# A graph-attention kernel: gather the first item's raw rows of x during the prologue and transform them in place

**Trace summary.** How to read it: one execution, slowest core, us unless ns; L and a number is a source line. 1 busy time by engine, 2 the same in 40 slices (tenths; PEclk the granted TensorE clock), 3 DMA queues, 4 the chain that set the end, 5 groups by cost and what they waited for, 6 DMA issues and landing times.

```text
span 2079.2 us, 64900 instructions
## 1 busy us (share of the span) xinstructions
PE 1902.6 (92%) x20434; PEld 1819.4 (88%) x20434; DVE 1896.7 (91%) x5698; ACT 1538.9 (74%) x3796; POOL 1490.6 (72%) x1578
## 2 busy tenths in 40 slices
PE   7589999999999999999999999999999999999996
PEld 6588899899889998989899889898999999899896
DVE  8589999999999999999999999999999999999995
ACT  4467777777777777777777777777777777777774
POOL 1477777777777777777777777777777777777770
PEclk9799999999999999999999999999999999999997
DMA  6533343433444444444444444444444443333430
GB/s 196 170 115 109 117 122 121 121 122 121 121 122 121 122 121 121 121 122 121 121 121 121 121 122 120 121 121 122 121 122 121 119 121 119 119 116 120 120 115 15
DMA packets 155973, 250.60 MB, mean 121 GB/s; under 512 B 51696, under 2 KB 116336, under 8 KB 155936
## 3 DMA queue, kind: packets, MB, share of 16 engines
q1 hardware_dynamic: 105920, 147.62, 23.1%
q0 software_dynamic: 50016, 102.53, 17.0%
HBM read 236.18 MB, written 13.83 MB: 120 GB/s over the span
## 4 chain that ended last, share of the span: by engine, by line
POOL 70%; issue 24%; DVE 2%; PE 1%; DMA 1%; POOLq 0%; ACT 0%; SPq 0%; DVEq 0%; ACTq 0%
POOL gx L459 70%; DMA px<-x_in 1%; PE pag L554 1%; DVE pf L842 0%; DVE pst L857 0%; DMA xl_tab<-pf 0%; DVE pmv L853 0%; POOLq L315 0%; POOLq L455 0%; PE pz L507 0%; DMA gx<-xl_tab,edg 0%; POOLq L469 0%; SPq L350 0%; PE pag L629 0%; PE pnd L571 0%
## 5 line engine op out<-in xcount | busy, mean ns | idle before, releaser
L459 POOL DMA_INDIRECT gx<-xl_tab,edg x1563 | 1482.9, 949 | 540.3 <-issue 540.3
L531 PE MATMUL pz<-w_e,ea 128*128 128x128 f32 x3126 | 560.1, 285 | 35.3 <-DMA gx<-xl_tab,edg 32.7
L531 PEld LDWEIGHTS pz<-w_e,ea 128*128 128x128 f32 x3126 | 443.8, 194 | 55.3 <-issue 52.5
L736 ACT ACTIVATE m<-m 128x1792 f32<-128x1792 bf16 x112 | 399.2, 3564 | 0.0
L681 ACT ACTIVATE zr<-pz 128x512 f32<-128x512 f32 (+1 forms) x447 | 241.1, 539 | 207.3 <-DVE pz L877 113.0
L554 PE MATMUL pag<-msg,m 128*128 128x136 f32 x3126 | 386.5, 282 | 1.6 <-DVE msg L1057 1.6
L554 PEld LDWEIGHTS pag<-msg,m 128*128 128x128 f32 x3126 | 374.7, 192 | 1.8 <-DVE msg L1057 1.8
L533 PE MATMUL pz<-gx,ident 128*128 128x128 f32 x1792 | 348.7, 277 | 0.0
L540 PE MATMUL pz<-xrw,mt 128*128 128x128 bf16 x4689 | 336.3, 220 | 0.0
L883 DVE SCALAR_TENSOR_TENSOR zl<-pz,zr 128x512 f32<-128x512 f32 (+1 forms) x447 | 274.6, 614 | 57.5 <-ACT zr L681 57.2
L540 PEld LDWEIGHTS pz<-xrw,mt 128*128 128x128 bf16 x4689 | 301.6, 98 | 5.4
(11 more groups left out here) (150 smaller groups left out, 2970.5 us busy)
## 6 DMA issues: line engine op xcount, KB each, us to landing
ea<-ea_t_in SPq DMA_DIRECT2D x112, 896.0 KB
gx<-xl_tab,edg POOLq DMA_INDIRECT x1563
xq<-x_in SPq DMA_DIRECT2D x112, 64.0 KB
xw<-x_in SPq DMA_DIRECT2D x112, 64.0 KB
out_rows<-ob SPq DMA_DIRECT2D x112, 64.0 KB
px<-x_in SPq DMA_DIRECT2D x33, 192.0 KB, 2.6
xl_tab<-pf SPq DMA_DIRECT2D x33, 192.0 KB, 2.2
drow<-dst_row_in SPq DMA_DIRECT2D x112, 56.0 KB
```

The source lines that it names most:

```text
L459: pool.indirect_dma_start(out=gx[:, j, c, :], out_offset=None, in_=xl_tab, in_offset=bass.IndirectOffsetOnAxis(ap=edg[:, j, 0, c:c + 1], a ...
L531: pe.matmul(pz[:, q % 2, k], ea[:, (j - 1) % 2, (c0 + k) * P:(c0 + k + 1) * P], w_e[:], start=k == 0, stop=False)
L736: nc.scalar.activation(m32[:, (j - 1) % UN], m16[:, (j - 1) % UN].rearrange("p n c -> p c n")[:, 0:CH], ACT.Copy).then_inc(a_m32, 1)
```

**Starting point.**

| | before |
|---|---|
| Median of three runs | 2080.03 us |
| Profiled execution: own time, span | 2080.92 us, 2079.2 us |
| PE busy | 1902.6 us (92%) |
| DVE busy | 1896.7 us (91%) |
| ACT busy | 1538.9 us (74%) |
| POOL busy | 1490.6 us (72%) |
| First gather begins, last gather begins | 72.7 us, 2030.7 us |
| Granted TensorE clock, mean | 0.985 |
| From 20 to 60 us: PE, DVE, ACT busy | 31.4, 38.9, 20.4 of 40 us |

**Computes.**

```python
h = layer_norm(x, ln1_w)
xl = (h @ lin_l_w.T + lin_l_b).reshape(n, 8, 16)
xr = (h @ lin_r_w.T + lin_r_b).reshape(n, 8, 16)
e = (edge_attr @ lin_edge_w.T).reshape(-1, 8, 16)
z = leaky_relu(xl[src] + xr[dst] + e, 0.2)
logits = einsum('ehc,hc->eh', z, att)
num = exp(logits - segment_max(logits, dst)[dst])
alpha = num / segment_sum(num, dst)[dst]
x1 = x + segment_sum(xl[src] * alpha[..., None], dst).reshape(n, d) + attn_bias
x2 = x1 + relu(layer_norm(x1, ln2_w) @ fc_w.T) @ proj_w.T
return layernorm(x + x2)
```

**Patch.** The 14 chunks of the first item are gathered from x, not from the table, as soon as its indices are loaded (at batch 12 of the prologue). Behind the 33 batches, five more parts (3, 3, 3, 3 and 2 chunks) send these rows through the same steps as a batch, and the result is written back into the slot. GpSimd's wait for the stored table moves from the first item to the second. The buffers for x become six, a load is issued when the batch six before is done, and stores are issued seven steps behind rather than five. The loop over the batches is unrolled on all engines.

```diff
 UP = 3
 BATCHES = 33
+RAW = 1
+PX = 6
+RAW_PARTS = [(c0, min(NB, CH - c0)) for c0 in range(0, CH, NB)]
+ALL_BATCHES = BATCHES + RAW * len(RAW_PARTS)
...
         more_i = sb("more_i", [P, 1], I32)
 
-        px = sb("px", [P, UP, NB, D])
-        rstd = sb("rstd", [P, BATCHES * NB])
+        px = sb("px", [P, PX, NB, D])
+        rstd = sb("rstd", [P, ALL_BATCHES * NB])
...
@@ -289,19 +293,27 @@
 
             return r * (per * UN // slots) + ((j - back) // slots + 1) * per
 
-        def batches(body, eng, depth, at_end=None):
-
-
-            for b in range(2 * UP):
-                body(b, b // UP, b % UP, 0, min(depth, b + 1))
-            with eng.Fori(2, BATCHES // UP) as t:
-                b0 = eng.snap(t * UP)
-                for s in range(UP):
-                    body(b0 + s, t, s, 0, depth)
-            if at_end:
-                at_end()
-            for s in range(depth - 1):
-                body(BATCHES + s, BATCHES // UP + s // UP, s % UP, s + 1, depth)
+        def batches(body, depth, total=ALL_BATCHES):
+
+            for b in range(total + depth - 1):
+                body(b, b // UP, b % UP, max(0, b - total + 1), min(depth, b + 1))
+
+        def raw_part(b):
+
+            if b < BATCHES:
+                return None
+            i, k = divmod(b - BATCHES, len(RAW_PARTS))
+            return (i,) + RAW_PARTS[k]
+
+        def rows_of(b):
+            part = raw_part(b)
+            return part[2] if part else NB
+
+        def wait_raw(eng, i, c0, m):
+
+            for q, (g0, n) in enumerate(GROUPS):
+                if c0 < g0 + n and g0 < c0 + m:
+                    eng.wait_ge(gathered[i][q], 16 * n)
 
         def group(w, q):
-            def xl_step(b, t, s, lo, hi):
-
-                if lo <= 5 < hi:
-                    k, at = (s - 5) % UP, t + (s - 5) // UP
-                    sp.wait_ge(p_add, b - 4)
-                    alone(sp, sp_passed)
-                    sp.dma_start(xlb[bass.ds(at, 1), k].rearrange("a p j d -> (a p) j d"), pf[:, k]).then_inc(xl_stored[k], 16)
-                if lo <= 0 < hi:
-                    if not (isinstance(b, int) and b < UP):
-                        sp.wait_ge(p_tr, b - (UP - 1))
-                        alone(sp, sp_passed)
-                        sp.wait_ge(p_bn, b - (UP - 1))
-                        alone(sp, sp_passed)
-                    load_rows(t, s)
-                    if isinstance(b, int) and b == UP:
-                        load_weights()
+            xb = x.rearrange("(b p j) d -> b p j d", p=P, j=NB)
+            xlb = xl_tab.rearrange("(b p j) d -> b p j d", p=P, j=NB)
+
+            def load_rows(b):
+
+                sp.dma_start(px[:, b % PX], xb[b]).then_inc(px_loaded[b % PX], 16)
 
             def load_edges(w, j):
 
@@ -364,13 +359,29 @@
                 sp.dma_start(edg[:, j], edges[:, bass.ds(g, 1)].rearrange("p a k c -> p (a k) c")).then_inc(idx_loaded[j], 16)
                 sp.dma_start(drow[0:CH * H, j, :], dst_row[bass.ds(g, 1)].rearrange("a c e -> (a c) e")).then_inc(idx_loaded[j], 16)
 
-            def first_edges():
-
-                sp.wait_ge(tables, 1)
-                load_edges(0, 0)
-
-            batches(xl_step, sp, 6, first_edges)
-            for w in range(1, UN):
+            def xl_step(b, t, s, lo, hi):
+
+                if lo <= 7 < hi:
+                    k = (b - 7) % UP
+                    sp.wait_ge(p_add, b - 6)
+                    alone(sp, sp_passed)
+                    sp.dma_start(xlb[b - 7], pf[:, k]).then_inc(xl_stored[k], 16)
+                if lo <= 0 < hi:
+                    if b >= PX:
+                        sp.wait_ge(p_tr, b - (PX - 1))
+                        alone(sp, sp_passed)
+                        sp.wait_ge(p_bn, b - (PX - 1))
+                        alone(sp, sp_passed)
+                    load_rows(b)
+                    if b == PX - 1:
+                        load_weights()
+                    if b == 2 * PX:
+                        sp.wait_ge(tables, 1)
+                        for w in range(RAW):
+                            load_edges(w, w)
+
+            batches(xl_step, 8, BATCHES)
+            for w in range(RAW, UN):
                 load_edges(w, w)
 
@@ -446,18 +457,19 @@
             nc.gpsimd.memset(accs[:, :, AW + H:AW + H + 1], 1.0).then_inc(consts, 1)
 
 
-            for s in range(UP):
-                pool.wait_ge(xl_stored[s], 16 * (BATCHES // UP))
-
             def gathers(w, j, r, groups=GROUPS):
                 pool.wait_ge(idx_loaded[j], in_slot(r, j, 0, UN, 32))
                 if not (isinstance(w, int) and w < UN):
                     pool.wait_ge(v_msg, done(w, UN))
+                rows = x if isinstance(w, int) and w < RAW else xl_tab
+                if isinstance(w, int) and w == RAW:
+                    for s in range(UP):
+                        pool.wait_ge(xl_stored[s], 16 * (BATCHES // UP))
                 alone(pool, pool_passed)
                 for q, (c0, m) in enumerate(groups):
                     for c in range(c0, c0 + m):
                         pool.indirect_dma_start(
-                            out=gx[:, j, c, :], out_offset=None, in_=xl_tab,
+                            out=gx[:, j, c, :], out_offset=None, in_=rows,
                             in_offset=bass.IndirectOffsetOnAxis(ap=edg[:, j, 0, c:c + 1], axis=0),
                         ).then_inc(gathered[j][q], 16)
 
@@ -498,24 +510,32 @@
 
                 if lo <= 2 < hi:
                     k = (s - 2) % UP
-                    if isinstance(b, int) and b == 2:
+                    if b == 2:
                         pe.wait_ge(centred, 1)
                     pe.wait_ge(p_ht, b - 1)
-                    if not (isinstance(b, int) and b < UP + 2):
+                    if b >= UP + 2:
                         pe.wait_ge(p_add, b - (UP + 1))
-                    for n in range(NB):
+                    m = rows_of(b - 2)
+                    for n in range(m):
                         ins = pe.matmul(p_out[k][:, n], pht[:, k, n * P:(n + 1) * P], w_lr[:, 0:D],
-                                        start=n == 0, stop=n == NB - 1)
+                                        start=n == 0, stop=n == m - 1)
                     ins.then_inc(p_mm, 1)
                 if lo <= 0 < hi:
-                    pe.wait_ge(px_loaded[s], t * 16 + 16)
-                    for n in range(NB):
-                        ins = pe.transpose(p_bank[s][:, n * P:(n + 1) * P], px[:, s, n], ident[:])
+                    part = raw_part(b)
+                    if part:
+                        i, c0, m = part
+                        wait_raw(pe, i, c0, m)
+                        for n in range(m):
+                            ins = pe.transpose(p_bank[s][:, n * P:(n + 1) * P], gx[:, i, c0 + n], ident[:])
+                    else:
+                        pe.wait_ge(px_loaded[b % PX], b // PX * 16 + 16)
+                        for n in range(NB):
+                            ins = pe.transpose(p_bank[s][:, n * P:(n + 1) * P], px[:, b % PX, n], ident[:])
                     ins.then_inc(p_tr, 1)
-                    if isinstance(b, int) and b in (0, 2, 3):
+                    if b in (0, 2, 3):
                         table_sums((0, 2, 3).index(b) + 1)
 
-            batches(p_step, pe, 3)
+            batches(p_step, 3)
             pe.wait_ge(scaled, 2)
             pe.wait_ge(consts, 11)
@@ -523,7 +543,7 @@
 
                 c0, n = groups[q]
                 if isinstance(w, int) and w == 1 and q < 2:
-                    pe.wait_ge(p_add, BATCHES)
+                    pe.wait_ge(p_add, ALL_BATCHES)
                 else:
                     pe.wait_ge(v_leak, group(w, q - 2))
                 pe.wait_ge(gathered[(j - 1) % UN][q], in_slot(r, j, 1, UN, 16 * GROUPS[q][1]) - 16 * (GROUPS[q][1] - n))
@@ -834,36 +856,45 @@
             def xl_step(b, t, s, lo, hi):
 
                 if lo <= 3 < hi:
-                    if not (isinstance(b, int) and b < 2 * UP):
+                    part = raw_part(b - 3)
+                    if not part and b >= 2 * UP:
                         dve.wait_ge(xl_stored[s], (t - 1) * 16)
                     dve.wait_ge(p_rstd, b - 2)
                     dve.wait_ge(p_mm, b - 2)
-                    for n in range(NB):
-                        ins = V.scalar_tensor_tensor(pf[:, s, n], p_out[s][:, n], rstd[:, bass.ds((b - 3) * NB + n, 1)],
+                    for n in range(rows_of(b - 3)):
+                        ins = V.scalar_tensor_tensor(gx[:, part[0], part[1] + n] if part else pf[:, s, n], p_out[s][:, n], rstd[:, (b - 3) * NB + n:(b - 3) * NB + n + 1],
                                                      b_lr[:, 0:D], ALU.mult, ALU.add)
...
+                        V.bn_aggr(pmv[:, k, n], pst[:, k, n]).then_inc(p_stats, 1 + (NB - m) * (n == m - 1))
                 if lo <= 0 < hi:
-                    dve.wait_ge(px_loaded[s], 16 * t + 16)
-                    for n in range(NB):
```

(56 more changed lines are left out.)

**Effect.** The edit hardly moved the run time (-0.44%).

The kernel after takes 2070.71 us (median of six runs, 2069.95 to 2072.12) against 2080.05 us for the kernel before in the same session. The ratio is 0.9956, with a 95% interval of 0.9943 to 0.9969, or 9.3 us less. The forecast was 2066 us.

The account below looks back on a forecast made before the run. GpSimd's gathers were taken to bound the kernel: 17.5 us saved, less 2 to 3 us for a later first table gather, ends gathers about 14.5 us earlier with the tail unchanged, giving 2066 us (2060 to 2074 in 8 of 10 cases).

Parts of the forecast that it names:

- GpSimd sets the time, and the change takes one item off its chain: GpSimd's gather queue, 94% of the chain: taking the first item's 14 gathers off it is worth 17.5 us.
- The first gather from the table moves by 2 to 3 us: End of the prologue: last batches share VectorE with raw parts, so the first table gather, at 72.7 us, moves 2 to 3 us.
- raw parts' share of VectorE: VectorE in the prologue: five raw parts with 14 tiles cost about 8.5 us, most of it after the last table row.
- unrolling and deeper loading: Prologue, bounded by VectorE, which idles about 1 us from 20 to 60 us: they bring at most about 1 us.
- All gathers end about 14.5 us earlier: GpSimd's queue: 17.5 us saved, less 2 to 3 us paid back at the first table gather, at 1.25 us per gather.
- TensorE and VectorE catch up by dropping their waits, in about half of the items: Item loop: TensorE's waits for gathers, 0.29 us per item, 32.7 us in all, are twice what is needed.
- TensorE and VectorE do not begin the first item earlier: First item: raw parts end near 77 us and the item's own preparation lies behind them, so its start gains nothing.
- The slots for gathered rows are no obstacle: Buffer slots for gathered rows: gathers run well under four items ahead, so they do not wait for free slots.
- The tail stays: End of the kernel: the 48 us behind the last gather stay.
- The way to a slower kernel (the waits only move to other places): TensorE's 0.29 us per item becomes other waits, raw parts add 8.5 us: 2088 us; slower by over 0.2% given 0.04.

**Why the prediction held, and which steps missed.**

**The main cause.** The kernel is paced by GpSimd's gathers, 0.944 us and a gap of 0.30 us each. The change takes 14 of them, 17.5 us, out of that queue by doing them at 29 to 46 us, inside the prologue. The last gather starts 9.9 us earlier and the kernel is 9.3 us faster (2080.05 to 2070.71 us; 2066 us were forecast, within 2060 to 2074). The other 7.4 us were lost because the remaining gathers became slower: their busy time above 0.944 us each rose from 7.4 to 14.8 us. A gather that begins while VectorE runs its once-per-item comparison of two SBUF operands (1.09 us) takes longer by what is left of that instruction, less 0.13 us; these gathers make up 5.8 of the 7.4 us. With a stand-in of the same length in that place, from the fifth item on, which leaves the one-hot matrix unmade, the kernel took 2063.0 us when its second operand lay in PSUM and 2075.2 us when it lay in SBUF (the kernel before took 2086.0 us in that session).

- *GpSimd sets the time, and the change takes one item off its chain.* Right. The chain was 94% gathers and gaps, and it is 87% after. With six buffers, deeper loading and unrolling but no raw item, the kernel stayed at 0.9992 of before (0.9982 to 1.0002), so the gain is the first item's gathers.
- *The first gather from the table moves by 2 to 3 us.* Wrong in size: it went from 72.7 to 73.0 us. With the same six buffers and unrolling but no raw item, it began at 70.2 us, 2.5 us earlier than before. That would pay for most of the raw parts' share of VectorE, which then costs about what was reckoned (70.2 to 73.0 us). The prediction had given unrolling and deeper loading at most 1 us. These are single traces, and two of the same prologue can differ by 1.3 us here.
- *All gathers end about 14.5 us earlier.* This is the step that missed by most: the last one starts 9.9 us earlier. The prediction took a gather's 1.25 us as fixed. It nearly is when the gathers set the pace: VectorE's comparison then begins under a gather already running, which is not stretched, and is all but over when the next one starts. When the gathers lead and TensorE and VectorE run freely at 17.1 us an item, every item's time holds 13 gathers (13 x 1.25 = 16.2 us) and 0.9 us of excess, 0.66 us of it at the comparison. An item needs 14, so the lead shrinks by one gather per item, and after about 15 items it is spent. Over the whole kernel 7.4 us of the gain were lost to slower gathers.
- *TensorE and VectorE catch up by dropping their waits, in about half of the items.* They did catch up, but after 15 items, since the slowed gathers came back to meet them. With the stand-in that reads PSUM it took 43 of 112 items, somewhat fewer than half: an item falls from 17.5 to 17.1 us, so it gains 0.4 us, and not the 0.29 us that TensorE's waits come to. That kernel ran at 0.9893 of before (0.9877 to 0.991) where its twin with two SBUF operands ran at 0.9945 (0.9929 to 0.9962).
- *TensorE and VectorE do not begin the first item earlier.* Right for the first product of the item (82.5 us before, 83.1 us after). But TensorE no longer waits for gathers in the second item (2.1 us before, 98 to 104 us), and VectorE's first product `msg` starts at 120.0 us instead of 123.0. 3 us of the gain were there at that point.
- *The slots for gathered rows are no obstacle.* Right: the gap before a gather stayed 0.30 us. But there was little to spare. The fifth item's gathers begin 4.6 us after their slot comes free (126.6 and 122.0 us), where it was 19.5 us before (144.5 and 125.0 us). Two items gathered ahead would have met this limit; that is an estimate from these starts.
- *The tail stays.* Right: 48.5 us from the last gather's start to the end before, 48.0 us after.
- *The way to a slower kernel (the waits only move to other places)* did not occur: TensorE's waits for gathers fell from 32.7 to 25.0 us.

That the time lies in the forecast range is in part luck. The term that was missing, 7.4 us, was partly offset by the first gather, which moved by 0.3 us and not by 2 to 3 us.

The Trainium skill, in SBUF — State Buffer, section "Who interferes with whom", says that a VectorE instruction with two SBUF inputs contends with a GpSimd instruction that reads SBUF, and the traces of the two stand-ins agree: a gather that started 0.30 us into the instruction took 1.60 us with two SBUF operands and 0.94 us with one of them in PSUM. The same section reports a probe in which `tensor_tensor` did not stall a DMA. Here the gather takes its indices from SBUF (`edg`), and 1.61 us for 0.94 was measured beside a `tensor_tensor`. That it is the read of the indices that waits is not shown; it was not tried by itself.

**What to carry to other kernels.**

A lead given to the queue that sets the pace is kept only if the queue's own rate doesn't depend on what the other engines do then. Look for its longest instances in the stretches where it leads, and see what runs beside them. Where GpSimd issues gathers with indices in SBUF and they set the pace, a long VectorE instruction with both operands in SBUF can cost them nearly its own length each time (0.97 us of 1.09 us at most here). With one operand in PSUM the cost vanished, as the stand-in showed; the real comparison was not tried so.

**What the runs showed of the hardware that was not expected.**

- An indirect DMA of GpSimd that starts under a two-SBUF-operand VectorE instruction is stretched by that instruction's remainder less 0.13 us: 0.67 us (1.61 for 0.94) at 176.75 us after, 0.63 us at 145.76 us before, 0.35 us at 177.56 us with the SBUF stand-in. bf16 and f32 do the same: 14 gathers over 1.3 us with either. Gathers that were running when the instruction began were not stretched by it.
- The gathers and VectorE's items lock in phase. With VectorE free at 17.1 us an item, the 1.61 us gather returned at 176.75, 193.88, 210.99 and 228.10 us, so the collision repeated item by item instead of averaging out. With the gathers setting the pace it nearly vanished: from 500 to 1000 us no gather of the kernel after took over 1.1 us.
- Unrolling and deeper loading without a raw item brought the first table gather forward by 2.5 us in one trace, though VectorE had been busy for 38.9 of 40 us in the prologue before (20 to 60 us). Which of the two did it was not taken apart.
